# Layer 1's shared expert ahead of the wait for the score stacks, and the expert rank from tile sums on VectorE

### What does this kernel compute?

```python
logits = x_flat @ gate_w.T
scores = softmax(logits)
_, topk_ids = top_k(scores, 2)
in_topk = one_hot(topk_ids, 8).sum(axis=1)
w = scores * in_topk                                   # gates
gu = einsum('nh,eih->nei', x_flat, experts_gate_up)    # routed experts
h = silu(gu[..., :176]) * gu[..., 176:]
...                                                    # down, weighted sum over experts
# shared expert, its output scaled by a gate:
# sigmoid(x_flat @ shared_expert_gate_w.T) * ((silu(x @ gate.T) * (x @ up.T)) @ down.T)
```

### What was edited?

Layer 1's wait for the stacks moves from ahead of unit 0 to ahead of unit 5; the maxima beside the shared expert all go to units 5 to 7 (30 in place of 33). The routing on VectorE, which ran ahead of all units, is dealt among the first three units: probabilities and best two behind unit 0's product, gates behind unit 1's, slots behind unit 2's (gate values behind unit 3's). `pe_rank` goes from ahead of unit 1's up-projection to behind unit 2's. In both layers, the sums over earlier tiles come from four doubling additions on VectorE behind a clear and a copy, so that TensorE needs two matmuls with ones in place of 15 and 16.

```diff
+        def tiles_before(x, back):
+            lo = 768 + 192 * x + E0 * (8 - back)
+            return rr[:, lo:lo + P].rearrange("p (t e) -> p t e", t=NT)
+
...
             link(V.tensor_tensor(gates[:, :, 0:E0], lg[:, :, 0:E0], sel[:, :, :], ALU.mult))
+            link(V.memset(rr[:, 2 * 384:3 * 384], 0.0))
+            link(V.tensor_copy(tiles_before(0, 0), sel[:, :, :]))
+            for i in range(4):
+                link(V.tensor_tensor(tiles_before((i + 1) % 2, 0), tiles_before(i % 2, 0), tiles_before(i % 2, 1 << i),
+                                     ALU.add))
...
-        R0_STEPS, R1_STEPS = 8 + 2 * NT, 11 + 2 * NT
+        R0_STEPS, R1_STEPS = 14 + 2 * NT, 17 + 2 * NT
...
             PE_.matmul(ps[:, bank, 0:P], tri[:, :], flat, start=True, stop=False, skip_group_check=True)
-            for s in range(1, NT):
-                PE_.matmul(ps[:, bank, s * E0:P], ones[:, :], flat[:, 0:P - s * E0], start=False, stop=(s == NT - 1),
-                           skip_group_check=True)
-            for t in range(NT):
-                PE_.matmul(ps[:, bank, P:P + E0], ones[:, :], sel[:, t, :], start=(t == 0), stop=(t == NT - 1),
-                           skip_group_check=True)
+            up_to = rr[:, 768 + 7 * E0:768 + 24 * E0]
+            PE_.matmul(ps[:, bank, 0:P], ones[:, :], up_to[:, 0:P], start=False, stop=True, skip_group_check=True)
+            PE_.matmul(ps[:, bank, P:P + E0], ones[:, :], up_to[:, P:P + E0], start=True, stop=True,
+                       skip_group_check=True)
...
-        SHARED_MAX = (0, 2, 4, 6, 9, 15, 21, 27, 33)
+        SHARED_MAX = (0, 0, 0, 0, 0, 0, 8, 16, 30)
...
             pe.wait_ge(w1[0], 32)
-            pe.wait_ge(s_stk1, 2 * len(PRODUCTS1) * 16 * NG)
             for k in range(2 * NG):
                 e, g = k // NG, k % NG
-                if k == 1:
-                    pe_rank(pe, R1, MC, 3)
+                if k == 5:
+                    pe.wait_ge(s_stk1, 2 * len(PRODUCTS1) * 16 * NG)
...
                 up1(pe, k, g, e, k == 0, beside)
+                if k == 2:
+                    pe_rank(pe, R1, MC, 3)
...
             route_logits(dve, R1)
-            route_probs(dve, R1)
-            route_top(dve, R1)
-            route_gates(dve, R1, True)
...
                 mult1(dve, k, k % 2, k >= 2)
-                for part in ((), (0, 1, 2), (3, 4), (5,))[min(k, 4) % 4]:
+                if k == 0:
+                    route_probs(dve, R1)
+                    route_top(dve, R1)
+                if k == 1:
+                    route_gates(dve, R1, True)
+                for part in {2: (0, 1, 2, 3, 4), 3: (5,)}.get(k, ()):
                     dve_slots(dve, R1, MC, R1_STEPS, part, 3)
```

### What does the profiler show before the change?

The page is one execution under the profiler, slowest core; times in us unless marked ns, Lnnn a source line. Parts: engine busy times, 40 slices in busy tenths (PEclk is TensorE's granted clock), DMA queues, the critical chain, the costliest instruction groups (busy, mean ns, idle before and its releaser), DMA issues.

```text
span 1302.4 us, 21331 instructions
## 1 busy us (share of the span) xinstructions
PE 1037.4 (80%) x7662; PEld 513.8 (39%) x7662; DVE 697.6 (54%) x1435; ACT 811.6 (62%) x1115; POOL 166.0 (13%) x147
## 2 busy tenths in 40 slices
PE   4767888888887777698644088688899998999998
PEld 3643242221217677665433055577322222222211
DVE  5555533121112333367756238698788887888601
ACT  5567969999994555465535111244566666666797
POOL 1000005400000000053520006200481000000000
PEclk9888989999999887857857578899899999999999
DMA  6000001200005544410009902366210000000000
GB/s 182 1 1 1 2 1 35 70 1 1 1 1 178 161 142 134 137 56 17 18 9 136 138 10 64 124 200 190 59 37 1 1 1 1 1 1 1 2 17 17
DMA packets 69552, 69.94 MB, mean 54 GB/s; under 512 B 8880, under 2 KB 55888, under 8 KB 69456
## 3 DMA queue, kind: packets, MB, share of 16 engines
q1 hardware_dynamic: 65296, 60.25, 18.0%
q0 software_dynamic: 4096, 8.40, 2.1%
q10 hardware_dynamic: 64, 0.01, 0.0%
HBM read 52.50 MB, written 16.06 MB: 53 GB/s over the span
## 4 chain that ended last, share of the span: by engine, by line
PE 50%; ACT 18%; DVE 13%; issue 10%; DMA 5%; POOL 2%; SPq 2%; ACTq 0%; DVEq 0%; POOLq 0%
ACT sb_ring L1999 9%; PE ps L1324 8%; PE ps L1249 7%; PE ps L1307 7%; PE ps L684 5%; DMA sb_xs<-xs_dram 2%; POOL xs_dram L1965 2%; DVE sb_mxp L1258 2%; PE ps L1070 2%; DVE sb_mxp L1266 2%; PE ps L795 2%; PE ps L1079 2%; DVE sb_ring L671 1%; DMA parts_dram<-sb_pT 1%; PE ps L940 1%
## 5 line engine op out<-in xcount | busy, mean ns | idle before, releaser
L1316 ACT ACTIVATE sb_ring<-ps 128x1024 f32<-128x1024 f32 x256 | 249.1, 1021 | 106.3 <-PE ps L1307 105.4
L1999 ACT ACTIVATE sb_ring<-ps 128x1024 f32<-128x1024 f32 (+1 forms) x288 | 255.4, 1029 | 26.2 <-PE ps L684 15.9
L1258 DVE TENSOR_REDUCE sb_mxp<-ps 128x512 f32 (+1 forms) x384 | 241.3, 684 | 55.6 <-PE ps L1249 55.6
L1249 PE MATMUL ps<-sb_stack 96*128 96x512 bf16 x512 | 186.2, 392 | 18.7 <-DVE sb_mxp L1266 10.9
L684 PE MATMUL ps<-sb_ring,sb_v_all 128*32 128x512 f32 (+3 forms) x1280 | 149.5, 548 | 17.7 <-DVE sb_ring L671 16.7
L1307 PE MATMUL ps<-sb_stack 98*128 98x512 bf16 x512 | 152.3, 384 | 11.1 <-DVE sb_mxp L1258 6.0
L1324 PE MATMUL ps<-sb_ring,sb_v_all 128*32 128x512 f32 x1024 | 138.1, 611 | 0.0
L658 PE MATMUL ps<-sb_stack 32*128 32x512 f16 (+3 forms) x640 | 93.3, 360 | 23.7 <-ACT sb_ring L1999 13.5
L1266 DVE TENSOR_REDUCE sb_mxp<-ps 128x1 f32<-128x512 f32 x128 | 82.5, 686 | 49.9 <-PE ps L1249 48.0
L1249 PEld LDWEIGHTS ps<-sb_stack 96*128 96x128 bf16 x512 | 45.6, 99 | 161.0 <-DVE sb_mxp L1258 107.5
L715 DVE COPY sb_oT<-ps 128x512 f32<-128x512 f32 x16 | 11.1, 691 | 151.0 <-PE ps L684 151.0
(11 more groups left out here) (246 smaller groups left out, 1495.8 us busy)
## 6 DMA issues: line engine op xcount, KB each, us to landing
sb_stack<-parts_dram SPq DMA_DIRECT2D x48, 128.0 KB, 6.6
sb_wup<-in_up SPq DMA_DIRECT2D x21, 256.0 KB, 2.6
sb_wdn<-in_dn SPq DMA_DIRECT2D x21, 256.0 KB, 3.0
sb_ring<-in_up SPq DMA_DIRECT2D x19, 256.0 KB, 2.6
sb_ring<-in_dn SPq DMA_DIRECT2D x19, 256.0 KB, 3.1
parts_dram<-sb_pT SPq DMA_DIRECT2D x8, 384.0 KB, 6.0
sb_wup<-in_up SPq DMA_DIRECT2D x15, 184.0 KB, 2.3
sb_xs<-xs_dram SPq DMA_DIRECT2D x40, 64.0 KB, 2.6
```

Source lines behind the costliest of these rows:

```text
L1249: PE_.matmul(ps[:, bank, :], q1s[0:KS1, ds(hd + h0, 1), q0 + P * t:q0 + P * (t + 1)].rearrange("p o q -> p (o q)"), k1s[0:KS1, ds(hd + h0, ...
L1258: V.tensor_reduce(mxp[:, u % 2, ds(4 * hd + t, 1), kc:kc + 1], ps[:, max_bank(t, kc, spare)[0], :].unsqueeze(1), AX.X, ALU.max).then_inc(M ...
L1316: S_.activation(ring[:, 2 * par + w, :], ps[:, 2 * w:2 * w + 2, :].rearrange("p b n -> p (b n)"), ACT.Exp, scale=float(HD1) ** -0.5).then_ ...
L1999: S_.activation(ring[:, 2 * par + u, 0:2 * w].rearrange("p (h q) -> p h q", h=2), ps[:, 2 * ((2 * n + u) % 3):2 * ((2 * n + u) % 3) + 2, 0 ...
```

### How fast was the old version?

| | us |
|---|---|
| median of 3 runs (1303.27 to 1307.4) | 1307.16 |
| the profiled execution | 1304.16 |
| its span | 1302.4 |
| first shared unit on TensorE | 753.17 |
| first product of the shared expert on VectorE | 758.42 |
| 24 slot steps on VectorE, 774.18 to 778.27 and 781.97 to 784.67 | 6.8 |
| last matmul of the shared expert ends | 821.1 |
| first matmul of the routed blocks | 829.19 |

### What did the forecast say?

The prediction took TensorE's 33.27 us wait for the stacks, which delays rank and scatter, to hold up the routed expert and everything after. Its sum was 36 + 3 - 2 = 37 us: 1270 us, range 1257 to 1287.

### Faster or slower?

New time over old: 0.9644, so faster.

The kernel after took 1259.78 us (median of 4 runs, 1256.69 to 1262.11), the kernel before beside it 1306.93: a ratio of 0.9644, 95% interval 0.9615 to 0.9673, which is 47.2 us less (42.7 to 50.3 by the interval). The profiled executions have spans of 1302.4 and 1254.9 us, 47.5 apart.

| stretch, by its first and last event | before, us | after, us | difference |
|---|---|---|---|
| start to the last copy of layer 0's attention output (VectorE) | 391.9 | 383.0 | -8.9 |
| to the last copy of the Q/K parts (ScalarE) | 330.1 | 324.9 | -5.2 |
| to the first matmul of layer 1's routed blocks | 107.2 | 71.5 | -35.7 |
| to the first score of layer 1's attention | 93.7 | 96.0 | +2.3 |
| to the end | 379.5 | 379.5 | 0.0 |

The account below looks back on a forecast made before the run.

Parts of the forecast that it names:

- The scatter starts 36 us earlier and nothing behind it gives that back.: Layer 1: with rank and five units ahead of the wait, the scatter starts about 749, not 785.5; 36 us stay.
- the slow rate: Layer 1's first units: projection times seen behind an idle stretch, about 5.5 us per up-projection and 3.6 per down-projection.
- The scatter, not the shared expert, sets the start of the routed blocks.: Layer 1: VectorE is busy with units 5 to 7 to about 782, the scatter ends near 791 and sets the start.
- In layer 0 the shorter rank takes a stop of TensorE out of the attention, perhaps 3 us.: Layer 0's attention: the rank's 62 matmul records shrink to four matmuls, removing a TensorE stop, perhaps 3 us.
- The routed stage of layer 1 gives 2 us back for three more maxima.: Layer 1's routed stage, nearly full on VectorE, gets 98 maxima for 95: 2 us lost.
- The rival, scatter issues slowed to 2.4 us by the stack loads: Layer 1: busy DMA slows issues from 1.27 us, stacks held up, scatter ends no earlier: 1312 us; chance of slower 0.03.

### Why was the prediction right in layer 1 and too small in layer 0?

The main cause of the measured 47.2 us is that the wait for layer 1's score stacks no longer stands ahead of the two things that the routed blocks need and that don't need the stacks: the scatter of the tokens (39 us of GpSimd issues behind routing and rank) and the shared expert. From the last copy of the Q/K parts the scatter started after 63.5 us before and after 27.8 us in the changed kernel, and the routed blocks began 35.7 us earlier. With the wait alone put back ahead of the shared expert, the kernel took 1287.18 us in place of about 1257.4 (the changed kernel on the scale of the same runs), and scatter and blocks started 30.4 us later; with only routing, rank and slots ahead of the wait it took 1274.17. Taken in this order, about half of the 30 us belongs to the early scatter (15.6 us) and half to the units that then fill the wait (14.8); the units alone ahead of the wait were not run. The second cause is the shorter rank in layer 0's attention, about 9 us.

Point by point:

- *The scatter starts 36 us earlier and nothing behind it gives that back.* It held: 35.7 us in the trace. That it came so close is partly luck, as the terms behind it missed in both directions. I had TensorE begin the first unit at 720, counted on the times of the kernel before; it waits for the end of the parts' copies, on the same times 723.5. Three up-projections and one down-projection were put at 20.1 us by the slow rate, and took 12.1: the granted clock was 0.55 from 709.43 to 714.60, but 1.00 from there to 721.50. Against the 2 us that the sum left for VectorE's steps stand a stop of 4.08 us for the gates and the rank's own 2.1 us, and from the rank's end to the first scatter issue it took 8.1 us, not 7. On the times of the kernel before the scatter so begins at 749.8, against 749 in the prediction.
- *What makes up the 36 us.* With the old rank put back in layer 1 alone the scatter starts 9.2 us later, with the wait put back 30.4 us later. The two overlap, since the old rank took longer in the early place (13.3 us as a whole, at a granted clock of 0.56 and then 0.50) than in the late one (8.2 us from 758.90 to 767.11, at 1.00 and then 0.86). With the wait back and the short rank, the routed blocks begin 101.9 us behind the parts' last copy, against 107.2 to 108.0 with the order and the rank of before. So in the late place the short rank, together with the dealt routing and the moved maxima, which no run takes apart, is worth 5 to 6 us, and the order then 30.
- *The scatter, not the shared expert, sets the start of the routed blocks.* It held, with 6.7 us to spare: VectorE ended the shared expert at 772.5, the first blocks were fetched at 779.2. I had reckoned 782 and 791 on the old times. How near the two are is seen with routing, rank and slots moved ahead of the wait and all units behind it: the scatter then starts 6.4 us earlier, the shared expert becomes the last to end, and the kernel takes 1274.17 us.
- *In layer 0 the shorter rank takes a stop of TensorE out of the attention, perhaps 3 us.* This is the step that failed, by its size. The stop was 9.27 us before and is 1.09 us after, and ScalarE stood idle for 8.54 us behind it: of the work that lay ready for it when the stop began, only 1.39 us of exponentials were left. The attention of layer 0 ends 8.9 us earlier, and with the tile sums in layer 0 alone the kernel took 1291.96 us against 1303.82. The prediction names no row for its 3 us; the row to take the term from is in the kernel before, the idle time of ScalarE (8.54 us) ahead of the exponential at 182.53 us.
- *The routed stage of layer 1 gives 2 us back for three more maxima.* The trace shows 2.3 us, but that isn't evidence: the stage took 91.7 to 94.2 us in four traces with 95 maxima and 93.1 to 96.0 in four with 98, so an effect of 1 or 2 us isn't resolved.
- *The rival, scatter issues slowed to 2.4 us by the stack loads:* it didn't happen. They kept 1.26 us each, the first of them while the DMA engines moved 161 GB/s (731 to 741), though few fell into the loads. With routing, rank and slots ahead of the wait, the first eight issues (733.29 to 742.19) fell into them, at 137 GB/s and before TensorE's wait for the stacks ended at 743.77, and stood 1.26 to 1.31 us apart. That wait ended 31.9 us behind the parts' last copy, against 31.2 to 32.1 in the traces of the kernel before, so the issues didn't hold up the stacks either.

With 9 in place of 3 and nothing for the give-back, the sum is 36 + 9 = 45 us, inside the measured 42.7 to 50.3; the forecast itself had 37. The remaining 2 us to the median aren't placed: layer 0's routed blocks alone vary by 6.4 us from trace to trace (147.6 to 154.0) with the same instructions, more than that rest. Likewise the 11.9 us for the tile sums in layer 0 alone are 2.7 more than that kernel's attention shows (9.2), and this too stays open.

### What carries over to other kernels?

Where engines run in order, a wait at the head of a stage holds up also what doesn't need it: look behind it for the instruction that the longest later chain hangs on (here four small matmuls ahead of 39 us of scatter issues), put that first, and fill the wait with work that must be done anyway; here the first brought 15.6 us and the second another 14.8. A side job on an engine that feeds another can cost nearly its full length: here a stop of 9.27 us cost the attention 8.9, as the engine that is fed had 1.39 us of work left; the row to read is that engine's idle time, not the busy time of the job. Before a few microseconds are put down to a change, trace the unchanged kernel again: here one stage differed by 6 us on its own.

### What did the runs show of the hardware?

TensorE's clock fell while the engine had no idle time by its records. These are three windows of the kernel before, around layer 0's rank (start and end, length, busy time of PE, PE's weight loads, DVE, ACT and POOL, granted clock, DMA share, GB/s):

```profile
172.60:176.20 3.60, 3.60 (x36) 3.59 (x33) 0.00 (x0) 1.39 (x2) 0.00 (x0) 1.00 0.02 5
...
178.70:181.20 2.50, 2.50 (x14) 2.50 (x13) 0.00 (x0) 0.00 (x0) 0.00 (x0) 0.50 0.00 0
181.20:185.00 3.80, 3.71 (x21) 0.90 (x21) 0.57 (x1) 1.53 (x2) 0.00 (x0) 0.50 0.00 0
```

It ran at 2.4 GHz (1.00) into the rank, was busy without a gap in 15 matmuls of 8 to 120 columns and then in 8-column matmuls, and by 178.7 stood at 1.2 GHz (0.50), where it stayed for the first scores after the rank, until about 185. A second trace of the kernel before shows the same, and so does layer 1's rank in the first one, in the same 8-column matmuls (1.00 from 762.4 to 764.4, 0.73 from 764.4 to 766.5). The Trainium skill's "TensorE: Matmul & The Clock Gate", section "Why this matters for your kernels", advises to leave no idle gaps between bursts of matmuls so that throughput doesn't drop. Here it dropped without one.

In that stretch weight loads fill TensorE's time as fully as its matmuls do. The record of a load of 128 columns of f32 lasts 192 ns at the full clock and 333 ns at half, against 96 to 98 ns in the median for 128 columns of bf16 (the stacks' products). The f32 records overlap: in layer 0's rank 30 pairs of load and matmul started within 3.27 us, one every 109 ns at the full clock, and with the old rank put back into the early place of layer 1, 32 pairs started within 6.82 us, one every 213 ns at half the clock. The Trainium skill's same page, section "LDWEIGHTS (loading the stationary operand)", puts a load's time at its columns alone; its formula gives an estimate of about 107 ns for 128 of them. The bf16 records and the pace of the f32 loads at the full clock lie near it; the f32 records at either clock and the pace at half the clock don't, and there the measurement decides. The 62 records with ones took 8.2 us in layer 0 and 12.4 us in the early place of layer 1, though half of them stream only 8 columns; that fits the loads setting their pace, but no run separates the loads from the matmuls.

Layer 0's routed blocks, the same instructions in all traces, took the longer the lower the clock granted in them was: 151.9 us at 0.91, 153.4 at 0.89, 158.2 at 0.87 and 159.2 at 0.85, first fetch transpose to last down-projection. Which of the two brings the other, these runs don't tell.
